# A decoder's first attention with loads in order of use and a finer relation chain, and feed-forward weights rounded one stage earlier

## The edit

In the first attention the loads are issued in another order and the relation rows are loaded in three parts; the values are padded after every fourth head rather than before; the relation chain takes channel 1 first and each channel has its own sum, logarithm and last exponential, spread over heads 0 to 11. In the middle stage each load has its own semaphore, the context work is done between the first tiles, and the feed-forward weights are loaded, rounded and stored to HBM between tiles 0 and 18 (their totals over partitions go through HBM instead of a TensorE product). The feed-forward stage loads the rounded weights.

```diff
             def relations(b):
-                sp.dma_start(lj[:], d["ljd"][:, bass.ds(b * S, S)].partition_broadcast(P)).then_inc(m["lj_in"], 16)
+                for c in (0, 2, 1):
+                    sp.dma_start(lj[:, c], d["ljd"][c, bass.ds(b * S, S)].partition_broadcast(P)).then_inc(m[f"lj_in{c}"], 16)
...
             relations(0)
+            queries(0, 0)
+            keys(0, 0)
             sp.dma_start(ident[:], d["ident"]).then_inc(m["id_in"], 16)
-            queries(0, 0)
-            for g in range(GR):
-                keys(0, g)
+            keys(0, 1)
             values(0)
             gates(1, 1)
+            keys(0, 2)
+            keys(0, 3)
             queries(1, 1)
...
-                    if k == 0 and z == 0 and h % GR == 0:
-                        pad_values(b, h // GR)
...
                                        aux[:, s, 4 + 2 * NH + h:5 + 2 * NH + h], ALU.mult, ALU.add).then_inc(m["u_done"], 1)
+                    if k == 0 and z == 0 and h % GR == GR - 1:
+                        pad_values(b, h // GR)
...
-                if h in (5, 9) and not final(v, z):
-                    relation_sum(v, z + 1, (h - 5) // 4)
+                if h in (4, 7) and not final(v, z):
+                    relation_sum(v, z + 1, int(h == 4))
...
-            def relation_log(v, z):
-                act.wait_ge(m["sum_done"], tile(v, z) * 2 + 2)
-                act.activation(rel[:, z % 2], rel[:, z % 2], ACT.Ln, bias=1.0).then_inc(m["ln_done"], 1)
+            def relation_log(v, z, c):
+                act.wait_ge(m["sum_done"], tile(v, z) * 2 + 2 - c)
+                act.activation(rel[:, z % 2, c], rel[:, z % 2, c], ACT.Ln, bias=1.0).then_inc(m[f"ln{c}_done"], 1)
...
-                        if h in (0, 2, 4, 6):
-                            relation(v, k, z + 1, b + 1 if k == PER - 1 and z == NT - 1 else None, h // 2)
-                        if h == 9:
-                            relation_log(v, z + 1)
-                        if h == 10:
-                            relation_end(v, z + 1)
+                        if h in (0, 1, 3, 4):
+                            relation(v, k, z + 1, b + 1 if k == PER - 1 and z == NT - 1 else None, {0: 2, 1: 3, 3: 0, 4: 1}[h])
+                        if h in (6, 9):
+                            relation_log(v, z + 1, int(h == 6))
+                        if h in (8, 11):
+                            relation_end(v, z + 1, int(h == 8))
```

The middle stage (the same splitting of waits on every engine is left out, as is the reordering of its own loads):

```diff
+            for n, w in enumerate(("L0_ffn_w_gateT", "L0_ffn_w_upT", "L0_ffn_w_downT")):
+                sp.dma_start(wf[n][:].rearrange("p (c n) -> p c n", c=KD if n < 2 else WIDE // D), rows_in(d[w])).then_inc(m[f"wf_in{n}"], 16)
             for tile in steps():
+                t = tile(0)
+                if t in (16, 17, 18):
+                    n = t - 16
+                    sp.wait_ge(m["wt_done"], n + 1)
+                    sp.dma_start(d["wt"][n], wt[n][:]).then_inc(m["wt_out"], 16)
...
-            act.wait_ge(m["w_in"], 16 * 9)
-            act.wait_ge(m["bks_done"], 1)
-            act.wait_ge(m["ctx_t"], 1)
...
+            def round_weights(t):      # VectorE, behind the work of tile t
+                if t == 8:
+                    dve.wait_ge(m["wall_in"], 16)
+                    dve.reduce_sum(wscale[:], wall[:].rearrange("p q n -> p n q"), AX.X).then_inc(m["wtot_done"], 1)
...
+                if t in (9, 10, 11):
+                    n = t - 9
+                    dve.tensor_scalar(wf[n][:], wf[n][:], wscale[:, n:n + 1], 1.0, ALU.mult, ALU.min).then_inc(m["clip_done"], 1)
+                if t in (12, 13, 14):
+                    n = t - 12
+                    dve.wait_ge(m["clip_done"], n + 1)
+                    dve.tensor_scalar(wf[n][:], wf[n][:], -1.0, ROUND, ALU.max, ALU.add).then_inc(m["add_done"], 1)
...
+            def round_weights(t):      # ScalarE
+                if t < 3:
+                    act.wait_ge(m[f"wf_in{t}"], 16)
+                    act.activation(wt[t][:], wf[t][:], ACT.Abs, accum_out=wsum[:, t:t + 1]).then_inc(m["abs_done"], 1)
...
+                if t in (13, 14, 15):
...
+                    act.activation(wt[n][:], wf[n][:], ACT.Identity, bias=rnd[:]).then_inc(m["wt_done"], 1)
...
+                if t == 0:
+                    context_keys()       # TensorE, behind tile 0's output projection
...
+                    context_values()     # TensorE, behind tile 0's normalised transposes
```

The feed-forward stage:

```diff
-            for n, w in enumerate(("L0_ffn_w_gateT", "L0_ffn_w_upT", "L0_ffn_w_downT")):
-                sp.dma_start(wf[n][:].rearrange("p (c n) -> p c n", c=KD if n < 2 else KI), rows_in(d[w])).then_inc(m[f"w_in{n}"], 16)
+            sp.dma_start(winv[:], d["winv"]).then_inc(m["wi_in"], 16)
+            for n in range(3):
+                sp.dma_start(wt[n][:], d["wt"][n]).then_inc(m[f"w_in{n}"], 16)
...
-                if s < 3:
-                    quantise_weights(s)
...
+            act.preload_act_table_set("silu_and_others")
...
-            for n in range(3):
-                absolute(n)
-                act.wait_ge(m["abs_done"], n + 1)
-            levels(0)
-            levels(1)
```

More of the change, by code:

```diff
@@ L531, in _ @@
                     z, h = x // NH, x % NH
-                    if k == 0 and z == 0 and h % GR == 0:
-                        pad_values(b, h // GR)
                     if h == 0:
-                        hold(pool, r.passed, m["rel_done"], tile(v, z) + 1)
+                        hold(pool, r.passed, m["rel1_done"], tile(v, z) + 1)
                     hold(pool, r.passed, m["ns_done"], head(v, x) + 1)
@@ L548, in relation_sum @@
             def relation_sum(v, z, c):
-                dve.wait_ge(m["ex_done"], tile(v, z) * 2 + c + 1)
+                dve.wait_ge(m["ex_done"], tile(v, z) * 2 + 2 - c)
                 dve.tensor_tensor(rel[:, z % 2, c], ex[:, 2 * c], ex[:, 2 * c + 1], ALU.add).then_inc(m["sum_done"], 1)
@@ L554, in mix @@
                 if h == 0:
-                    dve.wait_ge(m["rel_done"], tile(v, z) + 1)
+                    dve.wait_ge(m["rel0_done"], tile(v, z) + 1)
                 dve.wait_ge(m["u_done"], head(v, x) + 1)
@@ L584, in normalise @@
                 link.done()
-            for c in range(2):
+            for c in (1, 0):
                 relation_sum(0, 0, c)
@@ L603, in relation @@
                 s = slot_of(k, z)
-                if n == 0:
+                if n == 2:
                     act.wait_ge(m[f"aux_in{s}"], (v * NT + z - s) * 4 + 16)
-                    if b is not None:
-                        act.wait_ge(m["lj_in"], b * 16 + 16)
                     need(act, "sum_done", tile(v, z) * 2)
                 c, sign, bias = ((0, 1.0, 0), (1, 1.0, 1), (0, -1.0, 3), (2, 1.0, 2))[n]
+                if b is not None and n > 0:
+                    act.wait_ge(m[f"lj_in{c}"], b * 16 + 16)
                 ins = act.activation(ex[:, n], lj[:, c], ACT.Exp, bias=aux[:, s, bias:bias + 1], scale=sign)
@@ L637, in store @@
                 act.dma_start(d["attn"][bass.ds(tile(v, z) * P, P), :], row[:, z % 2]).then_inc(m[f"out{z % 2}"], 16)
-            for n in range(4):
+            for n in (2, 3, 0, 1):
                 relation(0, 0, 0, 0, n)
-            relation_log(0, 0)
-            relation_end(0, 0)
+                if n == 0:
+                    relation_log(0, 0, 1)
+            relation_end(0, 0, 1)
+            relation_log(0, 0, 0)
+            relation_end(0, 0, 0)
             for v, k, b in bodies(act):
@@ L738, in stage_mid0 @@
     AHEAD = 5
+    WIDE = 2048
+    ROUND = 12582912.0
     with ExitStack() as ctx:
@@ L764, in stage_mid0 @@
         x2 = r.sb("x2", [P, 4, D])
+        wf = [r.sb(f"wf{n}", [P, WIDE]) for n in range(3)]
+        wt = [r.sb(f"wt{n}", [P, WIDE], BF16) for n in range(3)]
+        wsum, wall = r.sb("wsum", [P, 3]), r.sb("wall", [P, P, 3])
+        wscale, winv, rnd = r.sb("wscale", [P, 3]), r.sb("winv", [P, 3]), r.sb("rnd", [P, 1])
         sc = r.ps("sc", [P, 3, 512])
@@ L797, in _ @@
             load(0)
[L798 to L803, removed]
-            ):
-                sp.dma_start(dst, src).then_inc(m["w_in"], 16)
+            for dst, src, name in (
+                (wo[:], rows_in(d["L0_attn_WoT"]), "wo_in"), (bo[:], d["L0_attn_bo"].partition_broadcast(P), "wo_in"),
+                (bk[:], d["L0_xattn_Wkv_b_cols"][:, 0:KD], "bk_in"), (bx[:], d["L0_xattn_out_b"].partition_broadcast(P), "bx_in"),
+                (hm[:], d["head_mask"], "hm_in"),
+                (wv[:], rows_in(d["L0_xattn_Wkv_wT"][:, D:2 * D]), "wv_in"),
+                (bv[:], d["L0_xattn_Wkv_b"][D:2 * D].partition_broadcast(SK), "wv_in"),
+                (wq[:], rows_in(d["L0_xattn_Wq_wT"]), "w_in"), (bq[:], d["L0_xattn_Wq_b_cols"], "w_in"),
+            ):
+                sp.dma_start(dst, src).then_inc(m[name], 16)
+            load(1)
             sp.dma_start(mski[:], d["mask_words"].rearrange("b k -> (b k)").partition_broadcast(P)).then_inc(m["fb_in"], 16)
@@ L812, in _ @@
```

(106 more changed lines are left out.)

66 lines of the change are left out of this document (29 added, 37 removed).

## What the kernel has to compute

```python
x = x + _L0_attn_ref(_layernorm(x, axis=-1), ...)      # relation-biased attention
x = x + _L0_xattn_ref(_layernorm(x, axis=-1), ctx_1024, fside_BxS2_0, mask_BxS2_bk0, ...)
x = x + _L0_ffn_ref(_layernorm(x, axis=-1), w_gate, w_up, w_down)

def _weight_quant(w):
    scale = 1.0 / jnp.clip(jnp.mean(jnp.abs(w)), 1e-05)
    wq = jnp.clip(jnp.round(w * scale), -1.0, 1.0) / scale
...
gate = silu(_bitlinear(x, w_gate)); up = _bitlinear(x, w_up)
return _bitlinear(gate * up, w_down)
```

## Where the time went without the edit

| what | value |
|---|---|
| median of 3 runs (lowest, highest) | 5847.61 us (5835.81, 5856.86) |
| profiled execution, its own time / its span | 5839.69 us / 5837.6 us |
| PE, DVE, ACT, POOL busy, whole span | 86%, 67%, 54%, 42% |
| first attention: first issue of a load, last store's issue | 137.89 us, 1552.33 us |
| middle stage: first load's issue, last VectorE operation | 1555.69 us, 1882.98 us |
| middle stage, 1610 to 1840 us: PE, DVE, ACT busy | 229.78, 208.13, 124.47 of 230 us |
| feed-forward stage: first load's issue | 1886.67 us |
| L616 and L621 ACT, 128x2048, one each a tile | 1.92 us each |
| L610 ACT, 128x1024, four a tile | 1.14 us each |

### One profiled run, no edit

How to read it: one execution, slowest core, us unless ns; L and a number is a source line. 1 busy time by engine, 2 the same in 40 slices (tenths; PEclk the granted TensorE clock), 3 DMA queues, 4 the chain that set the end, 5 groups by cost and what they waited for, 6 DMA issues and landing times. The chain is left out here.

```text
span 5837.6 us, 139849 instructions
## 1 busy us (share of the span) xinstructions
PE 5046.7 (86%) x53868; PEld 3302.1 (57%) x53868; DVE 3899.9 (67%) x6903; ACT 3133.8 (54%) x4732; POOL 2458.5 (42%) x2096
## 2 busy tenths in 40 slices
PE   7688888888798889788889989997889999989994
PEld 3455555555487544377778778885532333346674
DVE  5899999999796955544444434444689888844424
ACT  5899999999654845422222223333445666642221
POOL 1778787788565623343444432112530000001114
PEclk9899999999999999889999989998798999999997
DMA  5202020020111133422323321112652222232256
GB/s 169 50 17 53 14 49 21 26 36 13 39 45 51 54 132 154 163 95 99 105 101 107 107 96 63 46 51 54 164 147 43 45 46 46 44 97 68 77 161 188
DMA packets 441106, 457.16 MB, mean 78 GB/s; under 512 B 227874, under 2 KB 376728, under 8 KB 432272
## 3 DMA queue, kind: packets, MB, share of 16 engines
q1 hardware_dynamic: 418704, 397.99, 24.1%
q0 software_dynamic: 8192, 25.17, 1.3%
q10 hardware_dynamic: 13568, 25.17, 1.2%
HBM read 276.38 MB, written 171.82 MB: 77 GB/s over the span
## 5 line engine op out<-in xcount | busy, mean ns | idle before, releaser
L538 POOL TENSOR_SCALAR attn_u<-attn_rel,attn_aux 128x1024 f32<-128x1024 f32 x512 | 1088.5, 2126 | 267.6 <-DVE attn_nm L565 267.5
L689 PE MATMUL attn_tp<-attn_ident,attn_pr 128*128 128x128 f32 x4096 | 571.0, 283 | 242.8 <-ACT attn_pt L628 240.8
L3366 DVE TENSOR_REDUCE attn_mx<-attn_mp 128x1 f32<-128x512 f32 x1024 | 652.6, 685 | 91.7 <-PE attn_mp L3445 90.7
L689 PEld LDWEIGHTS attn_tp<-attn_ident,attn_pr 128*128 128x128 f32 x4096 | 446.7, 143 | 463.2 <-ACT attn_pt L628 325.7
L557 DVE SCALAR_TENSOR_TENSOR attn_u<-attn_rel,attn_aux,attn_u 128x1024 f32<-128x1024 f32 x512 | 681.6, 1331 | 26.6 <-POOL attn_u L538 18.0
L3430 ACT ACTIVATE attn_pt<-attn_st 128x1024 f32<-128x1024 f32 x512 | 506.5, 1022 | 283.3 <-PE attn_st L3456 282.7
L649 ACT ACTIVATE attn_pr<-attn_pr,attn_nm 128x1024 f32<-128x1024 f32 x512 | 603.6, 1179 | 85.4 <-DVE attn_nm L565 85.3
L565 DVE CUSTOM_DVE_ANT_0 attn_pr<-attn_u,attn_s 128x1024 f32<-128x1024 f32 x512 | 619.5, 1210 | 42.0 <-PE attn_s L680 30.5
L628 ACT ACTIVATE attn_pt<-attn_tp 128x512 f32<-128x512 f32 x1024 | 566.6, 623 | 8.1 <-issue 5.2
L3445 PE MATMUL attn_mp<-attn_kt,attn_qt 96*128 96x512 bf16 x1024 | 371.9, 394 | 17.6 <-DMA attn_qt<-s_q 16.6
L680 PE MATMUL attn_s<-attn_kt,attn_qt 96*128 96x512 bf16 x1024 | 315.5, 391 | 50.6 <-DMA attn_kt<-s_k 23.8
(11 more groups left out here) (549 smaller groups left out, 10720.0 us busy)
## 6 DMA issues: line engine op xcount, KB each, us to landing
s_qkv<-gin_qkv SPq DMA_DIRECT2D x32, 1536.0 KB, 5.0
core_qk<-s_qkv SPq DMA_DIRECT2D x32, 1024.0 KB, 5.0
attn_qt<-s_q SPq DMA_DIRECT2D x384, 64.0 KB, 3.0
attn_kt<-s_k SPq DMA_DIRECT2D x192, 128.0 KB, 4.2
moe_rows<-s_hid_s SPq DMA_DIRECT2D x78, 256.0 KB, 2.8
core_arow<-s_alr SPq DMA_DIRECT2D x32, 512.0 KB
core_grow<-s_gar SPq DMA_DIRECT2D x32, 512.0 KB, 3.6
core_vv<-s_qkv SPq DMA_DIRECT2D x32, 512.0 KB, 3.5
```

The lines of the kernel that those rows point to most:

```text
L538: pool.tensor_scalar(u[:, x % 4], rel[:, z % 2, 1], aux[:, s, 4 + NH + h:5 + NH + h], aux[:, s, 4 + 2 * NH + h:5 + 2 * NH + h], ALU.mult, ...
L689: ins = pe.transpose(tp[k][:, n], pr[:, x % BUF, (4 * k + n) * P:(4 * k + n + 1) * P], ident[:])
L3366: dve.reduce_max(mx[w % 2][:].rearrange("p h t a -> p (h t a)")[:, j:j + 1], bank(("row", number))[:], AX.X).then_inc(m["max_done"], 1)
```

## Expected

Loads bound the attention's start, nearly full VectorE and ScalarE its body, load waits and context work the middle stage's start, rounding passes the feed-forward start. 18 + 8 - 6 + 13 = 33 us off 5847.6 gives 5815 us, range 5796 to 5836.

## On the chip

The kernel now needs 0.62% less time.

The kernel after took 5800.31 us (median of 4 runs, 5797.92 to 5801.36) against 5848.72 us for the kernel before (median of 4 runs, 5835.81 to 5856.86). The ratio is 0.9938, with a 95% interval of 0.9922 to 0.9955: 0.62% faster, about 36 us of 5848.72 (26 to 46). The two medians themselves lie 48.4 us apart, since the runs of the kernel before spread over 21 us. The profiled execution took 5799.72 us; its span is 5797.9 us against 5837.6 us, 39.7 us shorter.

The account below looks back on a forecast made before the run.

Parts of the forecast that it names:

- Body of the attention: First attention's body: extra ScalarE work fits its idle time, shorter bursts may return VectorE idle time; zero, plus or minus 12 us.
- Start of the attention: First attention's start: value copies moved behind the fourth head let the first score come at about 156 us; 18 us gained.
- Middle stage: Middle stage: a wait per load and context products moved behind the first tile gain 8 us; rounding on VectorE costs 6.
- Feed-forward stage: Feed-forward stage: weights loaded ready bring the first gate product near 1895 us, next two tiles no longer wait; 13 us gained.
- The rival: First attention: neighbouring relation exponentials make ScalarE the limit, 1.5 us a tile, 48 us, giving 5863 us; chance 0.06.

## Afterwards

### Why the forecast of the total held and three of its terms did not

**The outcome.** The change made the kernel 0.62% faster (ratio 0.9938, 0.9922 to 0.9955), 5800.31 us against 5848.72. The main cause lies in the first attention, 30.2 us shorter: 17.4 us because ScalarE no longer does two long operations in neighbouring heads, and 12.9 us net at its start, where the loads come in order of use and GpSimd no longer waits for the value load first. The feed-forward stage brought 13.9 us, the middle stage lost 0.6. The untouched stages together took 3.9 us more. That makes 39.6 us, the difference of the two profiled spans but for 0.1 us. The execution profiled of the kernel before was 9 us faster than its median, so the 17.4 us are on the low side: with the old order of ScalarE's operations put back alone the kernel took 5822.72 us, 22.4 us more by medians.

**Body of the attention: forecast zero, plus or minus 12 us; measured 17.4 us shorter. This step failed.** It counted busy time: ScalarE gets slightly more work from halved operations (forecast 19 us; measured 22.9 us for the four operations) and idles enough to take it. It named VectorE's 53 us of idle time as what shorter bursts might give back, but did not look at what VectorE waited for, and credited nothing. The trace of the kernel before had the answer: 30.5 us of waits for score products between 200 and 1500 us. What counted was the stretch for which ScalarE is away from its copies. A logarithm of 1.96 us and an exponential of 1.97 us, one head apart, held up the copies out of PSUM, the memory that TensorE writes. TensorE's transposes then waited 1.07 and 1.55 us, the next scores stood behind them, and VectorE, 96% busy, lost 1.15 us. VectorE's idle time between 200 and 1500 us fell from 53 to 32 us, its waits for scores from 30.5 to 4.9. With the whole logarithm and exponential put back at heads 9 and 10, and nothing else, the attention stage took 1413.0 us instead of 1387.6. Tiles took 42.6 us instead of 42.1 there, and in single ones TensorE's granted clock also fell, which made them 43.8 us and longer; six more such falls than in the kernel before are most of the difference between 25.4 and 17.4 us. With the operations halved but left together the stage took 1428.4 us, with the halves spread and the rest of the chain at its old heads 1383.8 us. So halving alone does nothing, the new places of the exponentials and sums are not needed, and the halves have to be apart. Whether whole operations set apart would do as well was not run. The Trainium skill, "Perfetto Trace Analysis", section "Optimizing Scalar/DVE Operations", says that breaking up instructions may let work finish sooner where ScalarE or VectorE is not saturated but causes bubbles on other engines. The traces agree for the spread halves, at a ScalarE that was 95% busy (1291 of 1366 us), and show the limit: halves left back to back made the stage 15.4 us longer than whole operations did, for the most part through more falls of TensorE's clock (23 against 14).

**Start of the attention: forecast 18 us; measured 12.9 us.** The mechanism held in its main part: GpSimd's copies of the values no longer stand ahead of the first score, which came 19.5 us into the stage instead of 35.8, a gain of 16.4 us. The forecast had it wait for the relation factors; it waited 2.09 us for its product, and TensorE for a load. Of the 5.1 us that are missing, 1.6 lie ahead of the first score. The forecast took the values to be in time for the padding behind the fourth head. They were not: GpSimd waited 7.83 us for them and ScalarE 5.56 us for gates queued behind them, and the first tile took 3.5 us longer. With the padding later and those gates ahead of the values the first tile took 42.0 us instead of 45.9, so these two waits account for most of the other 3.5 us. (The same attention code took 44.7 us for that tile in another kernel, and the stage as a whole gained only 1.1 us.) The new order of the loads, the relation rows in three parts and the later padding were changed together; how the 16.4 us divide among them is not shown.

**Middle stage: forecast 8 us gained, 6 us lost; measured 8.0 us gained, 8.6 us lost.** The start was right: with a wait for each load and the context work moved, the first tile began 6.5 us into the stage and no longer 20.8, and of these 14.3 us 8.0 were left at its end. (The forecast's own start near 1562 us, less 8 us of context products put behind it, would give 6.5 us and not the 8 that it stated. The separate waits and the moved context work were not taken apart.) The rounding was priced at 6 us for VectorE alone. With the rounding taken out again the stage took 323.2 us instead of 331.5, so it costs 8.4 us. What the forecast left out is ScalarE's part: where its magnitude passes of 1.90 us stand, the first two steps from tile to tile took 10.11 and 10.21 us, without them 7.90 and 8.67, which is 3.8 of the 8.4 us. VectorE waited 1.50 us there for an exponential that stood behind such a pass. ScalarE looked free in the stage (124 of 230 us busy), but the chain of a tile runs through it.

**Feed-forward stage: forecast 13 us; measured 13.9 us.** The first gate product came 9.0 us after the stage's first load instead of 19.3, and the next tiles followed without rounding between them. Net of its price in the middle stage the move is worth 5.4 us.

**The total** was forecast at 5815 us and came to 5800.31. The terms measured 17.4 us more in the body, 5.1 us less at the start, 2.6 us less in the middle stage and 0.9 us more in the feed-forward stage: 10.6 us more gain in all, and 3.9 us of it was lost in untouched stages. By the profiled spans that is 39.7 us gained; the medians differ by 48.4, since the runs of the kernel before spread over 21 us. The total lies within the range of 5796 to 5836 us though the body lies outside its own, and there is luck in that: the gain nobody had counted was partly offset by the shortfalls at the start and in the middle stage and by 3.9 us in stages that nobody touched. The rival, two relation exponentials in neighbouring heads that make ScalarE the limit at 5863 us, did not come: with them put back to every second head, and the halves at heads 7 to 12, the attention stage took 3.8 us less, where the rival had priced their being neighbours at 48 us, and ScalarE was still idle for 57 of 1354 us in the body.

### What to carry to other kernels

Where two engines are both above 90% busy and a third stands between them with one or two buffers, look at the longest stretch for which the engine that empties those buffers is away, not at its sum of work, and read what the fullest engine waits for: two operations of 2 us in neighbouring heads cost at least 0.4 us a tile that four of about 1.2 us, spread over six heads, did not. Work moved into an earlier stage is not free on an engine that is half idle, if each tile's chain passes through it. If one in-order engine both prepares a load for later use and feeds everybody else, let it wait for that load as late as the first reader allows.

### What the runs showed of the hardware

The price of a late ScalarE was paid partly in TensorE's clock. With the old order of ScalarE's operations put back alone TensorE, busy for 2.94 of 4.50 us while its transposes waited for copies, went from a granted clock of 1.00 (2.4 GHz) to 0.51 (1.2 GHz), and VectorE was busy for only 1.01 of the next 3.4 us. Such a tile took 43.8 to 44.1 us instead of 42.6. Over 200 to 1500 us the granted clock was 0.99 with the halves spread, 0.98 with the old order and 0.97 with the halves together, while VectorE's idle time went from 30 to 60 and 75 us. The Trainium skill, "TensorE: Matmul & The Clock Gate", section "HAM oscillation — how this bites in real kernels", describes a kernel whose waits for loads between bursts of products bring the lower clock back with every burst. The traces agree in that falls come back behind waits, here waits for ScalarE: of 23 falls with the halves together 18 came within 8 us of the start of a tile's logarithms. But they did not come with every burst: in the kernel before TensorE was busy for 2.95 of 4.50 us at the same place of a tile, the clock stayed at 1.00, and VectorE was busy for 2.12 of the next 3.4 us. There 2 of 8 falls came behind the long operations, with the same operations and the new loads 8 of 14, and none in the kernel after and with the halves spread. Why one execution with these waits has more falls than another stays open.
